# Landing buffers and VectorE copies for two of three expert weights in a mixture-of-experts layer

## The chip, the cores and the metric

One Trainium2 chip, all eight of its cores. Each core takes two of the 16 sequences, with no exchange between the cores. The metric is the device time of the slowest core, in microseconds.

## The reference

Input `x` is 16 sequences of 2048 tokens of width 1024. Per core that is 4096 tokens.

```
x = x + layernorm(attention(layernorm(x)))        # the output is summed over queries: bqk,bqd->bkd
x = x + layernorm(ffn(layernorm(x)))

# ffn, per token t, 16 experts of inner width 512, and one shared expert of 1024:
scores = softmax(xt @ gate_w.T)                   # top 2 of 4 groups, then top 4 of their experts
h1 = xt @ w1[e];  h3 = xt @ w3[e]
y  = sum over the 4 chosen e of  c[t,e] * ((silu(h1) * h3) @ w2[e])
z  = (silu(xt @ ws1) * (xt @ ws3)) @ ws2
```

## The kernel before

It runs attention for both sequences first and converts the experts' weights to bf16 in HBM meanwhile (`wb1`, `wb3`, `wb2`, one megabyte for each expert and weight). Then the second layer runs as a row of *units* (`UNITS`), each a block of 256 tokens:

- six "A" units, the shared expert for the first blocks; beside them VectorE works out which tokens each expert gets (`slots`, `lists`), by small one-hot tiles in a ring of `RS` that TensorE sums
- `RT` = 79 "R" units, the routed ones. The tokens are sorted by expert and filled up to whole blocks, so neighbouring units often have the same expert, and the last units are empty. Since the number is fixed and the fill is not, all 79 are run
- ten "B" units, the shared expert for the other blocks, with the sums and the last layernorm.

For each R unit `i` (unit `n = NA + i`) the engines do the following, each in an order that is written out by hand:

- **TensorE** (`hidden`, `down`, `unit_T`): products with the first weight of `n` (line 859, 32 products of 256 columns), the down products of the unit before, `n - 1` (line 881, 16 of 512 columns), products with the third weight of `n` (line 859 again), with transposes of unit `n + 1` between them (line 750). `hidden` waits for the load of its weight: `t.wait_ge(d_w1 if first else d_w3, 16 * (i + 1))`.
- **ScalarE**: the silu, one half of each eviction of the down products (line 1123), the transposed rows.
- **VectorE**: the chosen expert's weight per token (`pick`, line 1427), the other half of the evictions of unit `n - 1` (`take_y`, line 1448), the products silu x h3 (`muls`, line 1439).
- **GpSimd**: only issues DMAs here, all in one queue: the three weights (`load_w`, line 567), the rows of the tokens (`gather_x`, line 577), and the two accumulations of a unit's results into `zd` in HBM (`add_y`, line 596, 128 rows of 4 KB each).

A weight is loaded through indices `widx`. Where unit `i` has the expert of unit `i - 1`, the indices are pushed out of range by `FAR`, and the load moves nothing, but is issued and completes like any other. Fifteen units bring a new expert, not counting the first. Each weight has one buffer in `RA`: `W1`, `W3`, `W2`. The load of the first weight of `i + 2` waits until TensorE has read that of `i + 1` (`t_h1`); the third is loaded when that of unit `i` has been read (`t_h3`), the second after the down products (`t_y`). An accumulation waits for both halves of its eviction (`s_y`, `v_y`):

```
def add_y(i, h):
    m = 2 * (NA + i) + h
    g.wait_ge(s_y, 4 * NA + 2 * i + h + 1)
    g.wait_ge(v_y, 2 * i + h + 1)
```

Of the kernel before, what the change touches and what calls it, by code (L numbers as in the profile page):

```python
# [26 lines left out]
NT = NB * TT  # L27
# [5 lines left out]
XC = D + 2 * NEXP  # L33
RS = 8

# [6 lines left out]
NA = 6  # L42
# [55 lines left out]
def build():  # L98
# [24 lines left out]
    with contextlib.ExitStack() as ctx:  # L123
# [33 lines left out]
        def sem(name):  # L157
            return ent(nc.semaphore(name))
# [20 lines left out]
        v_mul, v_y, v_z, v_w, v_stc, v_mc = [sem("v_" + n) for n in ("mul", "y", "z", "w", "stc", "mc")]  # L179
        v_wvT, v_wi = sem("v_wvT"), sem("v_wi")  # L180

# [76 lines left out]
        SW1, SW3, SW2 = RX[:, 0:8192], RX[:, 8192:16384], RM  # L258
        W1, W3, W2 = RAb[:, 0:4096], RAb[:, 4096:8192], RAb[:, 8192:12288]
        silu = [RA[:, 6144 + i * 1024:6144 + (i + 1) * 1024] for i in range(2)]  # L260
        ab = [RAb[:, 16384 + i * 2048:16384 + (i + 1) * 2048] for i in range(2)]
# [216 lines left out]
        def _(g):  # L478
# [86 lines left out]
            def load_w(dst, src, i, landed):  # L565

                g.indirect_dma_start(out=dst, out_offset=None, in_=src,  # L567
                                     in_offset=bass.IndirectOffsetOnAxis(ap=col(widx, i), axis=0),
                                     bounds_check=last_w, oob_is_err=False).then_inc(landed, 16)
# [29 lines left out]

            load_w(W1, wb1, 0, d_w1)  # L600
            load_w(W3, wb3, 0, d_w3)
            load_w(W2, wb2, 0, d_w2)
# [4 lines left out]
            gather_x(NA + 2)  # L607
            g.wait_ge(t_h1, 2 * (H0[NA] + 1))
            load_w(W1, wb1, 1, d_w1)
            for i in range(RT):  # L610
                n = NA + i
                if i >= 1:
                    g.wait_ge(t_y, 4 * n)
                    load_w(W2, wb2, i, d_w2)
                    add_y(i - 1, 0)
                    add_y(i - 1, 1)
                if i + 1 < RT:
                    g.wait_ge(t_h3, 2 * (H0[n] + 1))
                    load_w(W3, wb3, i + 1, d_w3)
                if i + 3 < RT:  # L620
                    gather_x(n + 3)
                if i + 2 < RT:
                    g.wait_ge(t_h1, 2 * (H0[n + 1] + 1))
                    load_w(W1, wb1, i + 2, d_w1)
            add_y(RT - 1, 0)
# [8 lines left out]
        def _(t):  # L634
# [202 lines left out]
            def hidden(n, hf, first, js=(0, 1)):  # L837
# [3 lines left out]
                if kind == "R":  # L841
                    t.wait_ge(d_w1 if first else d_w3, 16 * (i + 1))
                elif n == 0 and hf == 0:
                    t.wait_ge(d_sw, 96)
# [323 lines left out]
        def _(v):  # L1168
# [254 lines left out]
            def pick(i):  # L1423
# [6 lines left out]
                ins.then_inc(v_w, 1)  # L1430

            def muls(n, hf):
                hh = H0[n] + hf
                for j in range(2):
                    v.wait_ge(t_h3, 2 * hh + j + 1)
                    v.wait_ge(s_silu, 2 * hh + j + 1)
                    if n >= 2:
                        v.wait_ge(t_y, 4 * (n - 1))
                    v.tensor_tensor(out=ab[n % 2][:, hf * 1024 + j * 512:hf * 1024 + (j + 1) * 512],  # L1439
                                    in0=silu[hh % 2][:, j * 512:(j + 1) * 512], in1=bank(2 + j), op=ALU.mult).then_inc(v_mul, 1)  # L1440
# [103 lines left out]
            slot_run(25, 7)  # L1544
            lists()
            muls(5, 0)
            chosen()
            muls(5, 1)
            for n in range(NA, FIRST_B):
                pick(n - NA)  # L1550
                if n > NA:
                    take_y(n - 1)
                muls(n, 0)
            take_y(FIRST_B - 1)
            for n in range(FIRST_B, NU + 1):
# [47 lines left out]
```

## Time and profile before

| | |
|---|---|
| timed runs | 2308.78, 2327.91, 2393.34 us; median 2327.91 |
| profiled execution | 2307.5 us |
| its span (core 1, the slowest) | 2304.5 us, cores from 2242.8 |
| TensorE matmul, busy | 2106.4 us, 91% |
| VectorE / ScalarE / GpSimd, busy | 872.5 / 823.5 / 816.7 us |
| DMA, whole core | 352.90 MB, mean 153 GB/s |

The span is from the first to the last instruction of the slowest core; the profiled execution's own time lies 3.0 us above it. Busy shares are means over the whole program: attention, the routed units and the end have different limits. A wait that a view shows for an engine counts only where that engine is the one that all others follow, and a wait put down to a DMA names what the transfer writes.

### The profile page before, as it was taken

To read this page: it belongs to the slowest core of one execution; us is meant where nothing else is said; L and a number is where in the kernel's file an instruction comes from. 1 tells how busy PE (TensorE), PEld (TensorE's weight loads), DVE (VectorE), ACT (ScalarE), POOL (GpSimd) and SP (SyncE) were. 2 spreads that over 40 slices of the span, in tenths; PEclk is the share of its full clock that TensorE was granted. 3 is DMA by queue.
4 is the path that set the end of the run, shared out by engine and by line. 5 is a ranking of instruction groups with operands and counts; after the bars stand their busy time and mean duration, and the time that the engine had idled before them with its cause. 6 is when DMAs were issued, how large, how long until landed. Compare 5 with 4: busy or idle time off the path is not lost.

```text
span 2304.5 us, 41872 instructions; the slowest of 8 cores (2242.8 to 2304.5 us)
## 1 busy us (share of the span) xinstructions
PE 2106.4 (91%) x14908; PEld 1397.9 (61%) x14908; DVE 872.5 (38%) x2233; ACT 823.5 (36%) x1120; POOL 816.7 (35%) x700
## 2 busy tenths in 40 slices
PE   4999999989999899998898898899898898899996
PEld 2444445654444567766666666666676676677774
DVE  4611457743145455752222222222222222225544
ACT  3333234521323234223333333333333333335653
POOL 0000001110001010014665666666666666652433
PEclk9999999999999999999999999999999999999998
DMA  7899996757889947318777789877767867415972
GB/s 152 148 115 106 108 164 189 203 109 97 107 97 152 230 161 240 111 58 221 165 169 164 163 164 194 171 160 151 165 133 154 161 119 162 64 29 196 312 252 111
DMA packets 164617, 352.90 MB, mean 153 GB/s; under 512 B 48542, under 2 KB 83374, under 8 KB 158272
## 3 DMA queue, kind: packets, MB, share of 16 engines
q0 software_dynamic: 118608, 215.14, 54.8%
q1 hardware_dynamic: 45808, 135.10, 17.7%
q8 instruction: 124, 2.03, 0.4%
q14 instruction: 77, 0.63, 0.1%
HBM read 493.15 MB, written 192.15 MB: 297 GB/s over the span
## 4 chain that ended last, share of the span: by engine, by line
PE 66%; DMA 18%; issue 6%; POOL 3%; DVE 2%; ACT 2%; SPq 1%; another core or an unknown queue 1%; POOLq 0%; DVEq 0%; ACTq 0%
PE PS L859 25%; PE PS L881 11%; DMA RA<-wb,XNB 10%; PE PS L704 10%; PE PS L719 5%; PE PS L687 5%; PE PS L670 4%; DMA RG<-x 3%; PE PS L750 2%; POOL zd L596 2%; PE PS L738 2%; DMA RA<-Wv 1%; PE PS L815 1%; DMA x1d<-RG 1%; DMA XS<-x 1%
## 5 line engine op out<-in xcount | busy, mean ns | idle before, releaser
L859 PE MATMUL PS<-XS,RA 128*128 128x256 bf16 x5056 | 595.6, 277 | 83.2 <-DMA RA<-wb,XNB 72.9
L859 PEld LDWEIGHTS PS<-XS,RA 128*128 128x128 bf16 x5056 | 494.9, 99 | 154.5 <-issue 91.8
L567 POOL DMA_INDIRECT RA<-wb,XNB x237 | 240.5, 1015 | 373.0 <-issue 107.2
L1058 ACT COPY XS<-PS 128x1024 bf16<-128x1024 bf16 x190 | 192.1, 1011 | 442.8 <-PE PS L750 375.9
L1448 DVE TENSOR_SCALAR RA<-PS,RA 128x512 f32<-128x512 f32 x158 | 118.2, 751 | 500.1 <-PE PS L881 467.5
L881 PE MATMUL PS<-RA 128*128 128x512 bf16 x1264 | 290.1, 379 | 15.3 <-ACT RA L1123 8.7
L1439 DVE TENSOR_TENSOR RA<-RA,PS 128x512 bf16<-128x512 f32 x222 | 151.8, 687 | 372.1 <-PE PS L859 322.8
L596 POOL DMA_INDIRECT zd<-RA,XNB x158 | 252.8, 1600 | 48.4 <-issue 41.5
L719 PE MATMUL PS<-RV,RA 128*128 128x512 bf16 x1024 | 229.1, 383 | 7.0 <-DVE RG L1237 7.0
L1066 ACT ACTIVATE RA<-PS 128x512 f32<-128x512 f32 x222 | 130.6, 597 | 282.7 <-PE PS L859 238.4
L859 PE MATMUL PS<-XS,RX 128*128 128x256 bf16 x2048 | 231.7, 274 | 0.0
L704 PE MATMUL PS<-RX,RG 128*128 128x512 bf16 x1024 | 221.3, 379 | 2.1 <-ACT RG L995 2.1
L881 PEld LDWEIGHTS PS<-RA 128*128 128x128 bf16 x1264 | 121.9, 98 | 153.7 <-issue 27.9
L859 PEld LDWEIGHTS PS<-XS,RX 128*128 128x128 bf16 x2048 | 199.9, 98 | 23.6 <-issue 0.2
L577 POOL DMA_INDIRECT RT<-xn2d,XNB x158 | 162.1, 1026 | 113.3 <-DVE XNB L1413 70.8
L511 POOL DMA_DIRECT2D wb<-w x48 | 38.3, 798 | 418.0 <-PE PS L704 212.7
L719 PEld LDWEIGHTS PS<-RV,RA 128*128 128x128 bf16 x1024 | 101.0, 100 | 124.4 <-issue 12.2
L704 PEld LDWEIGHTS PS<-RX,RG 128*128 128x128 bf16 x1024 | 100.0, 98 | 123.4 <-issue 3.2
L1213 DVE TENSOR_REDUCE smx<-PS 128x1 f32<-128x2048 f32 x32 | 73.3, 2292 | 235.2 <-PE PS L704 235.2
L557 POOL CAST RG<-RG 128x1024 bf16<-128x1024 f32 x32 | 34.2, 1068 | 303.6 <-ACT RG L1024 243.0
L1123 ACT ACTIVATE RA<-PS,RA 128x512 f32<-128x512 f32 x158 | 107.4, 687 | 95.7 <-PE PS L881 83.5
L750 PE MATMUL PS<-identb,RT 128*128 128x128 bf16 x1520 | 116.9, 219 | 13.9 <-ACT XS L1058 6.6
(190 smaller groups left out, 2015.1 us busy)
## 6 DMA issues: line engine op xcount, KB each, us to landing
wb<-w POOLq DMA_DIRECT2D x48, 1024.0 KB, 17.8
RG<-x SPq DMA_DIRECT2D x32, 512.0 KB, 8.7
x1d<-RG SPq DMA_DIRECT2D x32, 512.0 KB, 5.7
RV<-x1d SPq DMA_DIRECT2D x32, 512.0 KB
RG<-zd SPq DMA_DIRECT2D x32, 512.0 KB, 8.3
out<-RV SPq DMA_DIRECT2D x32, 512.0 KB, 6.2
zd<-RG SPq DMA_DIRECT2D x20, 512.0 KB, 8.0
RA<-x SPq DMA_DIRECT2D x16, 512.0 KB, 8.7
```

Of the source, the lines that this page charges most:

```text
L567: g.indirect_dma_start(out=dst, out_offset=None, in_=src, in_offset=bass.IndirectOffsetOnAxis(ap=col(widx, i), axis=0), bounds_check=last_ ...
L577: g.indirect_dma_start(out=Xg[n % 3][:, h * XC:(h + 1) * XC].bitcast(F32), out_offset=None, in_=xn2d, in_offset=bass.IndirectOffsetOnAxis( ...
L596: g.indirect_dma_start(out=zd, out_offset=bass.IndirectOffsetOnAxis(ap=col(lidx, 2 * i + h), axis=0), in_=Y[m % 4], in_offset=None, bounds ...
L704: ins = t.matmul(bank(4 * (qb % 2) + kc), GT[:, dt * S + qb * P:dt * S + (qb + 1) * P], xnT[:, dt * S + kc * CH:dt * S + (kc + 1) * CH], s ...
L719: ins = t.matmul(bank(2 * (kb % 2) + dh), Ab[:, qc * S + kb * P:qc * S + (kb + 1) * P], V[:, qc * D + dh * 512:qc * D + (dh + 1) * 512], s ...
L750: ins = t.transpose(bankb(7)[:, a * P:(a + 1) * P], Xg[n % 3][:, q * XC + a * P:q * XC + (a + 1) * P], identb[:])
L859: ins = t.matmul(bank((0 if first else 2) + j)[:, (gp % 2) * 256:(gp % 2 + 1) * 256], W[:, c0:c0 + P], XT[n % 2][:, a * 256:(a + 1) * 256] ...
L881: ins = t.matmul(bank(y_bank(n, q, dh)), ab[n % 2][:, a * 256 + q * P:a * 256 + (q + 1) * P], W[:, a * D + dh * 512:a * D + (dh + 1) * 512 ...
L1058: s.copy(blocks(XT[n % 2], DS)[:, :, q * P:(q + 1) * P], blocks(bankb(7), DS)).then_inc(s_xT, 1)
L1066: s.activation(silu[hh % 2][:, j * 512:(j + 1) * 512], bank(j), AF.Silu).then_inc(s_silu, 1)
L1439: v.tensor_tensor(out=ab[n % 2][:, hf * 1024 + j * 512:hf * 1024 + (j + 1) * 512], in0=silu[hh % 2][:, j * 512:(j + 1) * 512], in1=bank(2 ...
L1448: v.tensor_scalar(out=Y[m % 4][:, 512:1024], in0=bank(y_bank(n, q, 1)), scalar1=col(wsl, m - 2 * NA), scalar2=None, op0=ALU.mult).then_inc ...
```

## The change

`RS` goes from 8 to 7, which frees the second half of the buffer `RG` for two new landing buffers, `L1` and `L3`. The loads of the first and third weight go there. VectorE copies each into the old place, `W1` or `W3`, once in every R unit, whether the expert is new or not (`copy_first`, `copy_third`). TensorE waits for the copies instead of the loads, the loads wait for the copies instead of the products, and both are issued for unit `i + 2` in turn `i`; so far the third was issued for `i + 1`. The second weight keeps its buffer. Lines below the first change shift: line 567 is 568 now, 577 is 578, 596 is 597, 1427 is 1431, 1439 is 1461 and 1448 is 1470; the copies are lines 1443 and 1452.

```diff
@@ -31,7 +31,7 @@
 ISQ = 1.0 / 32.0
 FAR = 4096
 XC = D + 2 * NEXP
-RS = 8
+RS = 7
 
 
 
@@ -177,7 +177,7 @@
         v_nb, v_vs, v_sta, v_x1, v_stb, v_mb = [sem("v_" + n) for n in ("nb", "vs", "sta", "x1", "stb", "mb")]
         v_lmax, v_ek, v_mm, v_p1, v_pos, v_I, v_idx = [sem("v_" + n) for n in ("lmax", "ek", "mm", "p1", "pos", "I", "idx")]
         v_mul, v_y, v_z, v_w, v_stc, v_mc = [sem("v_" + n) for n in ("mul", "y", "z", "w", "stc", "mc")]
-        v_wvT, v_wi = sem("v_wvT"), sem("v_wi")
+        v_wvT, v_wi, v_c1, v_c3 = sem("v_wvT"), sem("v_wi"), sem("v_c1"), sem("v_c3")
 
         s_setup, s_wvT, s_sd1, s_n1, s_xnT, s_u, s_M, s_G, s_exp = [sem("s_" + n) for n in ("setup", "wvT", "sd1", "n1", "xnT", "u", "M", "G", "exp")]
         s_sda, s_sdb, s_xn2, s_xfT, s_lg, s_lexp = [sem("s_" + n) for n in ("sda", "sdb", "xn2", "xfT", "lg", "lexp")]
@@ -257,6 +257,7 @@
 
         SW1, SW3, SW2 = RX[:, 0:8192], RX[:, 8192:16384], RM
         W1, W3, W2 = RAb[:, 0:4096], RAb[:, 4096:8192], RAb[:, 8192:12288]
+        L1, L3 = RGb[:, 8192:12288], RGb[:, 12288:16384]
         silu = [RA[:, 6144 + i * 1024:6144 + (i + 1) * 1024] for i in range(2)]
         ab = [RAb[:, 16384 + i * 2048:16384 + (i + 1) * 2048] for i in range(2)]
         Y = [RA[:, 10240 + i * 1024:10240 + (i + 1) * 1024] for i in range(4)]
@@ -597,16 +598,19 @@
                                      in_=Y[m % 4], in_offset=None, bounds_check=last_x, oob_is_err=False,
                                      compute_op=ALU.add).then_inc(d_add[j % 4], 16)
 
-            load_w(W1, wb1, 0, d_w1)
-            load_w(W3, wb3, 0, d_w3)
+            g.wait_ge(d_zero, 16 * (NT - 2 * NA))
+            load_w(L1, wb1, 0, d_w1)
+            load_w(L3, wb3, 0, d_w3)
             load_w(W2, wb2, 0, d_w2)
             g.wait_ge(v_idx, 1)
             g.wait_ge(d_pb, 32)
             gather_x(NA)
             gather_x(NA + 1)
             gather_x(NA + 2)
-            g.wait_ge(t_h1, 2 * (H0[NA] + 1))
-            load_w(W1, wb1, 1, d_w1)
+            g.wait_ge(v_c1, 1)
+            load_w(L1, wb1, 1, d_w1)
+            g.wait_ge(v_c3, 1)
+            load_w(L3, wb3, 1, d_w3)
             for i in range(RT):
                 n = NA + i
                 if i >= 1:
@@ -614,14 +618,14 @@
                     load_w(W2, wb2, i, d_w2)
                     add_y(i - 1, 0)
                     add_y(i - 1, 1)
-                if i + 1 < RT:
-                    g.wait_ge(t_h3, 2 * (H0[n] + 1))
-                    load_w(W3, wb3, i + 1, d_w3)
+                if i + 2 < RT:
+                    g.wait_ge(v_c1, i + 2)
+                    load_w(L1, wb1, i + 2, d_w1)
                 if i + 3 < RT:
                     gather_x(n + 3)
                 if i + 2 < RT:
-                    g.wait_ge(t_h1, 2 * (H0[n + 1] + 1))
-                    load_w(W1, wb1, i + 2, d_w1)
+                    g.wait_ge(v_c3, i + 2)
+                    load_w(L3, wb3, i + 2, d_w3)
             add_y(RT - 1, 0)
             add_y(RT - 1, 1)
 
@@ -839,7 +843,7 @@
                 kind, i = UNITS[n]
                 hh = H0[n] + hf
                 if kind == "R":
-                    t.wait_ge(d_w1 if first else d_w3, 16 * (i + 1))
+                    t.wait_ge(v_c1 if first else v_c3, i + 1)
                 elif n == 0 and hf == 0:
                     t.wait_ge(d_sw, 96)
                 if hf == 0 and first:
@@ -1429,6 +1433,24 @@
                                                  accum_out=col(wsl, 2 * i + h))
                 ins.then_inc(v_w, 1)
 
+            def copy_first(i):
+
+                v.wait_ge(d_w1, 16 * (i + 1))
+                if i == 0:
+                    v.wait_ge(t_av, NT)
+                else:
+                    v.wait_ge(t_h1, 2 * (H0[NA + i - 1] + 1))
+                v.tensor_copy(W1, L1).then_inc(v_c1, 1)
+
+            def copy_third(i):
+
+                v.wait_ge(d_w3, 16 * (i + 1))
+                if i == 0:
+                    v.wait_ge(t_av, NT)
+                else:
+                    v.wait_ge(t_h3, 2 * (H0[NA + i - 1] + 1))
+                v.tensor_copy(W3, L3).then_inc(v_c3, 1)
+
             def muls(n, hf):
                 hh = H0[n] + hf
                 for j in range(2):
@@ -1543,14 +1565,20 @@
             muls(4, 1)
             slot_run(25, 7)
             lists()
+            copy_first(0)
             muls(5, 0)
             chosen()
+            copy_third(0)
             muls(5, 1)
             for n in range(NA, FIRST_B):
                 pick(n - NA)
+                if n + 1 < FIRST_B:
+                    copy_first(n + 1 - NA)
                 if n > NA:
                     take_y(n - 1)
                 muls(n, 0)
+                if n + 1 < FIRST_B:
+                    copy_third(n + 1 - NA)
             take_y(FIRST_B - 1)
             for n in range(FIRST_B, NU + 1):
                 for p, (turn, _, kind) in enumerate(PAIRS):
```

GpSimd in the routed stretch, one turn before. `wb1`, `wb3` and `wb2` are the three weights in HBM, `xn2d` the rows of the tokens, `zd` the sums:

```order
L567 DMA RA<-wb1,XNB 128x4096 [waits t_h1]
L567 DMA RA<-wb2,XNB 128x4096 [waits t_y]
L596 DMA zd<-RA,XNB 4096x1024 [waits s_y,v_y,d_add2,d_add3]
L596 DMA zd<-RA,XNB 4096x1024 [waits s_y,v_y]
L567 DMA RA<-wb3,XNB 128x4096 [waits t_h3]
L577 DMA RT<-xn2d,XNB 128x528 [waits t_x,v_w]
```

And the same turn now:

```order
L568 DMA RG<-wb3,XNB 128x4096 [waits v_c3]
L568 DMA RA<-wb2,XNB 128x4096 [waits t_y]
L597 DMA zd<-RA,XNB 4096x1024 [waits s_y,v_y,d_add2,d_add3]
L597 DMA zd<-RA,XNB 4096x1024 [waits s_y,v_y]
L568 DMA RG<-wb1,XNB 128x4096 [waits v_c1]
L578 DMA RT<-xn2d,XNB 128x528 [waits t_x,v_w]
```

The first and the third weight's loads have changed places around the accumulations and the rows: it is now the first weight's load that stands right behind the two accumulations.

VectorE in the routed stretch, one turn before. `pick` (two rows), `take_y` (two rows), `muls`:

```order
L1427 SCALAR_TENSOR_TENSOR RA<-RT,RA 128x16 [waits d_xg2]
L1427 SCALAR_TENSOR_TENSOR RA<-RT,RA 128x16
L1448 TENSOR_SCALAR RA<-PS,RA 128x512 [waits t_y,d_add2,v_w]
L1448 TENSOR_SCALAR RA<-PS,RA 128x512 [waits t_y,d_add3,v_w]
L1439 TENSOR_TENSOR RA<-RA,PS 128x512 [waits t_h3,s_silu,t_y] x2
```

And now:

```order
L1431 SCALAR_TENSOR_TENSOR RA<-RT,RA 128x16 [waits d_xg0]
L1431 SCALAR_TENSOR_TENSOR RA<-RT,RA 128x16
L1443 COPY RA<-RG 128x4096 [waits d_w1,t_h1]
L1470 TENSOR_SCALAR RA<-PS,RA 128x512 [waits t_y,d_add2,v_w]
L1470 TENSOR_SCALAR RA<-PS,RA 128x512 [waits t_y,d_add3,v_w]
L1461 TENSOR_TENSOR RA<-RA,PS 128x512 [waits t_h3,s_silu,t_y] x2
L1452 COPY RA<-RG 128x4096 [waits d_w3,t_h3]
```

The copy of the first weight stands ahead of the evictions and waits for its load; that of the third stands behind the products.

## Rows read from the trace of the kernel before

**Rows 1.** The page's first line.
```profile
span 2304.5 us, 41872 instructions; the slowest of 8 cores (2242.8 to 2304.5 us)
```
**Rows 2.** The page's chain that ended last, shares of the span.
```profile
PE 66%; DMA 18%; issue 6%; POOL 3%; DVE 2%; ACT 2%; SPq 1%; another core or an unknown queue 1%; POOLq 0%; DVEq 0%; ACTq 0%
PE PS L859 25%; PE PS L881 11%; DMA RA<-wb,XNB 10%; PE PS L704 10%; PE PS L719 5%; PE PS L687 5%; PE PS L670 4%; DMA RG<-x 3%; PE PS L750 2%; POOL zd L596 2%; PE PS L738 2%; DMA RA<-Wv 1%; PE PS L815 1%; DMA x1d<-RG 1%; DMA XS<-x 1%
```
**Rows 3.** Waits of TensorE: us in total, times, longest.
```profile
PE PS L859 <- DMA RA<-wb,XNB: 72.9, 39, 4.0
```
**Rows 4.** Instructions of lines 859 and 596: ns min/median/max, first and last start.
```profile
L859 PE MATMUL PS<-XS,RA x5056: 269/273/421, 1027.9 to 2063.7; 128*128 128x256 bf16 x195
...
L596 POOL DMA_INDIRECT zd<-RA,XNB x158: 1547/1599/1642, 1054.0 to 2073.4; - x158
```
**Rows 5.** Timeline, two starts of first-weight products: start, us, instruction.
```profile
1499.98 3.66 PE L859 MATMUL PS<-XS,RA 128*128 128x256 bf16 x32
...
1511.32 3.66 PE L859 MATMUL PS<-XS,RA 128*128 128x256 bf16 x32
```
**Rows 6.** Timeline, TensorE behind the longest wait: [idle before <- releaser].
```profile
1253.68 5.22 PE L859 MATMUL PS<-XS,RA 128*128 128x256 bf16 x32 [3.98 <-DMA RA<-wb,XNB]
```
**Rows 7.** Timeline, GpSimd in a unit without a new expert.
```profile
1883.71 1.64 POOL L596 DMA_INDIRECT zd<-RA,XNB  x1 [0.27 <-issue]
1885.62 1.59 POOL L596 DMA_INDIRECT zd<-RA,XNB  x1 [0.27 <-issue]
1887.48 1.05 POOL L567 DMA_INDIRECT RA<-wb,XNB  x1 [0.27 <-issue]
```
**Rows 8.** Stretches: us, TensorE busy, its granted clock, DMA share, GB/s.
```profile
1236.50:1240.50 4.00, 4.00 (x41) 1.00 0.78 266
1241.00:1247.00 6.00, 5.95 (x49) 1.00 1.03 173
1885.80:1893.20 7.40, 7.40 (x60) 1.00 1.03 169
1893.20:1895.60 2.40, 1.58 (x18) 1.00 0.67 147
2013.00:2064.00 51.00, 50.23 (x429) 1.00 0.14 33
```
**Rows 9.** DMA from 1883 to 1895 us: busy tenths in 40 slices, and packets by size.
```profile
DMA  0001000009900002899999999999989999994744
...
DMA packets 830, 1.59 MB, mean 132 GB/s; under 512 B 448, under 2 KB 448, under 8 KB 829
```
**Rows 10.** Timeline, TensorE in the unit of rows 7.
```profile
1894.28 3.65 PE L859 MATMUL PS<-XS,RA 128*128 128x256 bf16 x32 [0.82 <-DMA RA<-wb,XNB]
```
**Rows 11.** Timeline, another unit: GpSimd's first accumulation, TensorE's third-weight products.
```profile
1269.42 1.62 POOL L596 DMA_INDIRECT zd<-RA,XNB  x1 [0.27 <-issue]
...
1280.49 3.65 PE L859 MATMUL PS<-XS,RA 128*128 128x256 bf16 x32 [1.32 <-DMA RA<-wb,XNB]
```
**Rows 12.** Instructions of four VectorE lines: ns min/median/max, first and last start.
```profile
L1221 DVE TENSOR_SCALAR RV<-RV,smx x32: 485/486/745, 218.6 to 722.7; 128x1024 bf16<-128x1024 bf16 x32
L1393 DVE TENSOR_SCALAR RG<-XNB,RV x128: 205/245/469, 941.8 to 1008.3; 128x128 f16<-128x128 f16 x128
L1502 DVE COPY RT<-PS x4: 692/692/692, 26.7 to 40.0; 128x1024 bf16<-128x1024 bf16 x4
L1448 DVE TENSOR_SCALAR RA<-PS,RA x158: 741/751/753, 1050.2 to 2071.7; 128x512 f32<-128x512 f32 x158
```
**Rows 13.** The stretch of the accumulations: busy PE, PEld, DVE, ACT, POOL; clock, DMA share, GB/s.
```profile
1054.00:2002.00 948.00, 846.88 (x6927) 635.62 (x6926) 220.77 (x577) 325.91 (x432) 597.35 (x505) 0.98 0.77 158
```
**Rows 14.** Timeline, GpSimd's first accumulation of an earlier unit.
```profile
1239.04 1.62 POOL L596 DMA_INDIRECT zd<-RA,XNB  x1 [0.27 <-issue]
```
**Rows 15.** Timeline, the one VectorE scaling of line 1221 beside GpSimd's DMA issues.
```profile
719.33 1.49 POOL L549 DMA_DIRECT2D RX<-ws  x2
...
720.33 0.74 DVE L1221 TENSOR_SCALAR RV<-RV,smx 128x1024 bf16<-128x1024 bf16 x1
```

## The prediction

> **What bounds the kernel now.** I read the spans of the cores first, then the chain of waits, TensorE's waits, and the timelines of two or three units in the middle of the routed stretch, because the change touches nothing else. Core 1 is the slowest [rows 1]. The reader is to see in the chain that TensorE has 66% of it and DMA 18%, of which the expert weights landing in `RA` are 10 points; line 859, the products that read W1 and W3, is the largest single line [rows 2]. TensorE's own waits say the same in time: 72.9 us in 39 waits, 4.0 us at the longest, for `RA<-wb,XNB` [rows 3]. That is what the change is aimed at.
>
> The routed stretch is 1027.9 to 2063.7 us, 79 units [rows 4]. A unit that waits for nothing takes 11.34 us: its first-weight products start at 1499.98 and those of the next one at 1511.32 [rows 5]. 79 of these are 896 us, so the stretch loses 140 us. Apart from the 73 us of waits there are their echoes: after an idle of 3.98 us the 32 products took 5.22 us instead of 3.66 [rows 5, 6].
>
> What makes a load late is read from one unit without a new expert. GpSimd issues the two accumulations of a unit at 1883.71 and 1885.62 and the third weight's load at 1887.48 [rows 7]. The DMA engines are idle until 1885.8, and then full (share 1.03) until 1893.2 [rows 8]. Of the 830 packets between 1883 and 1895 only one is as large as a weight row (8 KB) [rows 9], so the load at 1887.48 was a skipped one: its expert had not changed, and all its indices point outside. Still TensorE waited for it until 1894.28 [rows 10]. So a load that moves nothing completes only when the two accumulations ahead of it in the same queue have landed. That is 10.57 us after the first accumulation was issued. I found the same at 1269.42 to 1280.49, 11.07 us [rows 11]. At present this hurts little, since the load is needed two thirds of a unit later, and nothing that the accumulations need stands behind it in less than two units.
>
> **The change part by part.**
>
> *TensorE.* The waits on DMA go, in their present form, for -73 us; the slow products behind the long ones go with them, nine at 1.6 us, some -14 us (an estimate from 5.22 less 3.66; I counted nine such runs in the timeline). In their place products wait for VectorE's copies.
>
> *The copies.* 2 x 79 on VectorE, 128x4096 bf16. No such copy is in the trace. The nearest rows are the tensor_scalar of bf16 within SBUF: 0.486 us for 1024 columns, 0.245 for 128 [rows 12]. Their slope, 0.27 ns a column, gives 0.486 + 3072 x 0.27 = 1.3 us. The other end is the copy out of PSUM, 0.692 us for 1024 [rows 12]: four of them are 2.8 us. Nothing there can come out below zero, since the copies are new work. I take 1.3, as the row from SBUF is the nearer one. VectorE has room: 221 us busy in 948 now [rows 13]; 2.6 us a unit more is 205 us. By itself that costs nothing.
>
> The Trainium skill, "VectorE: DVE Perf Modes", section "Side-by-side: where the cycles go for N=2048 bf16", has a copy of 2048 columns at 693 ns in its fastest mode and 1224 ns in the one below. Doubling the streamed part would make 1.2 us here; the sum would stay as it is.
>
> *The order on VectorE, which decides.* In a turn VectorE now does: copy of the first weight for the next unit, then the two evictions of the unit before (`take_y`), then the products. The copy waits for its load. The load of that buffer is issued on GpSimd right behind the two accumulations of the unit before. And the next accumulation waits for `take_y` (v_y). So there is a ring of one turn: accumulation issued, both landed and the load behind them complete, copy, first eviction, next accumulation. Its length:
> - first accumulation's issue to the load's completion seen by an engine: 10.57 and 11.07 where TensorE waited for it, which are the late ones. The early end: the accumulations of the unit whose first is issued at 1239.04 [rows 14] had moved their data by 1247.0 (share 1.03 from 1241 [rows 8]), 8.0 us after; with 0.5 us for completion, half of what lies between 1893.2 and 1894.28 [rows 8, 10], 8.5. I take 10.3; bounds 8.5 and 11.1.
> - the copy 1.3 (to 2.8)
> - the first eviction, 0.75 [rows 12]
> - release of GpSimd, 0.3, from the 0.27 us before each issue [rows 7].
>
> Sum 12.65 us; bounds 10.85 (then TensorE's 11.34 rules) and 13.45, or 14.95 with the slow copy.
>
> GpSimd itself is no limit: 597 us busy in the 948 us of 73 units [rows 13] and 0.27 ahead of each of seven issues make 10.1 us a unit, and the second weight's load is issued while the ring waits.
>
> Only units that carry rows are in the ring. The quiet end from 2013 on (DMA share 0.14 against 0.77 [rows 8, 13]) is made of empty units. The accumulations run from 1054.0 to 2073.4 [rows 4]; those behind 2002 are (2073.4 - 2002) / 11.34 = 6, so 73 units are in the ring and fill 1054 to 2002, 948 us, 13.0 us each. After the change 73 x 12.65 = 923 us before experts change.
>
> *New experts, 15 of them.* A load that really moves 1 MB takes 4.0 us at share 0.78 and 266 GB/s [rows 8], say 3.5 us. The first weight's is inside the ring: +3.5. The third and second weight's fall into the time in which the queue would be empty: copy, eviction, release and 2.1 us until an issue shows as traffic, 4.45 to 4.75 us, of which gathered rows take 2.4 x 0.67 = 1.6 [rows 8]; each overshoots by about 0.35. Together 4.2 x 15 = 63 us. In all 986 against 948: +38 us.
>
> *Edits at about nothing.* The ring of slot tiles goes from 8 to 7: one of its parts is 0.245 us [rows 12] and VectorE builds ahead of TensorE; a tile's eight parts would be some 2 us if one such wait came open, and I take 0. The first copy stands ahead of the products of block 5 and may hold them 1.3 us; I book 1 us. The wait for the zero rows stands ahead of loads that are needed only at 1027.9; I book nothing, at most the 1 us of an issue. If VectorE falls behind with the copy of the third weight, 4.4 us behind the ring's first copy against TensorE's 7.5, it is still early.
>
> *The sum.* 2304.5 + 38 + 1 = 2343.5 us of span. The profiled execution took 2307.5, 3.0 around its span, so 2346.5. The three timed runs have a median of 2327.9, 20.4 higher; I add the same 39 us to it: **2367 us**. The fastest core is now 62 us ahead [rows 1]; such cores should lose more than core 1, since the ring is equally long on all.
>
> **The rivals.**
>
> *The waits go and nothing comes (chance 0.14).* For it: TensorE's 73 us are real, and all 39 waits name this tile. Against it: the completion behind accumulations shown above. It needs that completion some 9.0 us after the issue, so that the ring stays under 11.34. Gain 73 + 14: 2241 us.
>
> *The ring is there but short (0.20).* Completion at about 9.5 us makes 11.85: 73 x 11.85 + 63 = 928, -20 us: 2309 us.
>
> *VectorE and GpSimd hold each other up (0.18).* The place is the first copy beside the second weight's issue, and the third's beside an accumulation's. Once in the trace a VectorE operation of this kind lay beside the issue of a DMA on GpSimd: it took 0.74 instead of 0.49 us [rows 12, 15]. That is +0.25 and would be +18 us at each turn, inside my range. If instead one waits for the whole of the other, 1.0 us in the ring, this is 73 us more: 2440 us. It decides from 0.1 us a turn on, as the forecast is 7 us from the 2% line. The Trainium skill, "SBUF — State Buffer", section "SBUF: two separate sides", says that the shared port pair is an exclusive lock held for the full instruction. By that rule the 2440 us would follow; the row above shows a quarter of a microsecond.
>
> *A slow copy (0.05).* 2.8 us: 1.5 us more in 73 turns, +110 us, 2477 us.
>
> **How the numbers follow.** The forecast, a ring of 12.65 us, has 0.43; the rivals have 0.14, 0.20, 0.18 and 0.05. A run of this kernel can tell about 2% from no change, 46 us. Faster by more: the first rival, and nothing else, 0.14. Slower by more: the last two (0.23) and the part of the forecast with a ring of 12.8 us or more, 0.20: 0.43. Within 2%: 0.43. The range goes from 2290 (the short ring with a margin, the full gain left out) to 2440.
>
> **What would show it.** In the profile after: no wait of line 859 on DMA, but about 1.3 us a turn on VectorE's first copy; turns of about 12.6 us also where no expert is new; VectorE's copies of 1.3 us with their idle time put down to DMA `RG<-wb,XNB`; GpSimd's accumulations waiting for VectorE's eviction; about the same spans on all cores. Turns of 11.34 us would prove the ring wrong. A copy above 2 us, or GpSimd's issues grown by a microsecond, would prove one of the last rivals.

## The result, and the profile after

The changed kernel takes 2367.2 us (median of 4 runs, 2359.3 to 2487.9), the one before 2319.9 (4 runs, 2308.8 to 2393.3): a ratio of 1.022, 95% interval 1.014 to 1.029. It is slower: the interval lies clear of no change, but it leaves open whether the loss is above or below 2%. The profiled execution took 2359.6 us against 2307.5. In some runs of each kernel one die has a lower granted clock and longer spans; such runs don't count in the ratios and among the times of the experiments, and where few others remain I compare the spans of the other die's cores.

The cores of the two profiled executions, us from the first to the last instruction:

| core | 0 | 1 | 2 | 3 | 4 | 5 | 6 | 7 |
|---|---|---|---|---|---|---|---|---|
| before | 2300.3 | 2304.5 | 2268.8 | 2267.1 | 2242.8 | 2258.3 | 2246.9 | 2267.6 |
| after | 2357.3 | 2333.4 | 2358.0 | 2350.3 | 2355.0 | 2353.5 | 2341.9 | 2355.5 |

Before, they lie 62 us apart, after, 25. Core 1 lost 29 us, core 4 112 us. Something of the same length on all cores has taken the place of what differed.

The page's first line and its chain, as [rows 1, 2]:

```profile
span 2358.0 us, 42175 instructions; the slowest of 8 cores (2333.4 to 2358.0 us)
...
PE 50%; DMA 23%; issue 10%; POOL 7%; DVE 7%; SPq 1%; ACT 1%; DVEq 1%; POOLq 0%; ACTq 0%
PE PS L863 13%; DMA RG<-wb,XNB 11%; PE PS L708 9%; PE PS L885 8%; PE PS L723 5%; PE PS L691 5%; POOL zd L597 4%; PE PS L674 4%; DMA RT<-xn2d,XNB 4%; DMA RG<-x 2%; DVE RA L1470 2%; DMA RA<-wb,XNB 2%; PE PS L742 2%; PE PS L754 2%; DMA RA<-Wv 1%
```

TensorE's part fell from 66% to 50%. The landing buffers (`RG<-wb,XNB`) have 11%, and the accumulations (`zd`, L597) and VectorE's eviction (L1470) are in the chain. These are the links of a ring.

Waits of TensorE, of VectorE and of GpSimd on core 2 (us in total, times, longest), as [rows 3]:

```profile
PE PS L754 <- DMA RT<-xn2d,XNB: 136.6, 46, 6.3
...
PE PS L885 <- DMA RA<-wb,XNB: 10.6, 9, 2.3
...
PE PS L863 <- DVE RA L1443: 2.2, 3, 0.9
```
```profile
DVE RA L1443 <- DMA RG<-wb,XNB: 632.1, 76, 13.6
```
```profile
POOL zd L597 <- DVE RA L1470: 211.8, 63, 7.9
```

No product with the first or third weight waits for a DMA any more; 72.9 us of [rows 3] are gone. In their place TensorE waits 136.6 us at the transposes of the gathered token rows. VectorE waits at 76 of its 79 first copies, and GpSimd at 63 of the accumulations for VectorE.

Two turns of the ring on core 2 (timeline: start, us, instruction, [idle before <- releaser]). The load that the second copy waits for is the one issued at 1821.84:

```profile
1814.27 1.23 DVE L1443 COPY RA<-RG 128x4096 bf16<-128x4096 bf16 x1 [10.88 <-DMA RG<-wb,XNB]
1815.41 1.40 DVE L1470 TENSOR_SCALAR RA<-PS,RA 128x512 f32<-128x512 f32 x2
...
1816.45 0.61 PE L754 MATMUL PS<-identb,RT 128*128 128x128 bf16 x8 [3.59 <-DMA RT<-xn2d,XNB]
...
1816.89 5.32 PE L863 MATMUL PS<-XS,RA 128*128 128x256 bf16 x32
1817.06 1.61 POOL L597 DMA_INDIRECT zd<-RA,XNB  x1 [5.26 <-DVE RA L1470]
1818.86 1.23 DVE L1452 COPY RA<-RG 128x4096 bf16<-128x4096 bf16 x1 [0.85 <-DMA RG<-wb,XNB]
1818.98 2.55 POOL L597 DMA_INDIRECT zd<-RA,XNB  x1 [0.31 <-issue]
...
1821.84 1.06 POOL L568 DMA_INDIRECT RG<-wb,XNB  x1 [0.31 <-issue]
...
1826.74 1.23 DVE L1443 COPY RA<-RG 128x4096 bf16<-128x4096 bf16 x1 [6.46 <-DMA RG<-wb,XNB]
1827.88 1.40 DVE L1470 TENSOR_SCALAR RA<-PS,RA 128x512 f32<-128x512 f32 x2
1829.53 2.24 POOL L597 DMA_INDIRECT zd<-RA,XNB  x1 [0.70 <-DVE RA L1470]
```

From 1817.06 the reader can follow the ring once around: accumulation, 9.68 us until the copy starts, 1.14 until the eviction starts, 1.65 until the next accumulation, 12.47 in all. A unit that waits for nothing takes 11.34 [rows 5]. The products behind the wait are slow again (5.32 us for 32, 3.66 otherwise), as in [rows 6].

The lengths of the parts, from source rows of core 2 (ns min/median/max, first and last start) and two groups of the page (busy, mean ns):

```profile
L1443 DVE COPY RA<-RG x79: 1226/1227/1472, 1010.8 to 2102.0; 128x4096 bf16<-128x4096 bf16 x79
```
```profile
L597 POOL DMA_INDIRECT zd<-RA,XNB x158: 1547/1617/2662, 1048.9 to 2127.0; - x158
```
```profile
L597 POOL DMA_INDIRECT zd<-RA,XNB x158 | 298.3, 1888 | 246.2 <-DVE RA L1470 211.8
L1443 DVE COPY RA<-RG 128x4096 bf16<-128x4096 bf16 x79 | 97.9, 1240 | 643.6 <-DMA RG<-wb,XNB 632.1
```

The accumulations lasted from 1054.0 to 2073.4 on the slowest core before [rows 4], 1019 us, and last 1078 now.

### The profile page after: what moved, and what is told of

Read it like the earlier page. It is cut to its first block, busy times and chain, and to the rows that moved or that the text cites. A ratio compares the mean times of both kernels' runs of the same rounds, so it can differ in the third digit from the quotient of the medians.

```text
span 2358.0 us, 42175 instructions; the slowest of 8 cores (2333.4 to 2358.0 us)
## 1 busy us (share of the span) xinstructions
PE 2106.3 (89%) x14735; PEld 1405.2 (60%) x14908; DVE 1038.8 (44%) x2391; ACT 828.7 (35%) x1120; POOL 884.3 (38%) x700
## 4 chain that ended last, share of the span: by engine, by line
PE 50%; DMA 23%; issue 10%; POOL 7%; DVE 7%; SPq 1%; ACT 1%; DVEq 1%; POOLq 0%; ACTq 0%
PE PS L863 13%; DMA RG<-wb,XNB 11%; PE PS L708 9%; PE PS L885 8%; PE PS L723 5%; PE PS L691 5%; POOL zd L597 4%; PE PS L674 4%; DMA RT<-xn2d,XNB 4%; DMA RG<-x 2%; DVE RA L1470 2%; DMA RA<-wb,XNB 2%; PE PS L742 2%; PE PS L754 2%; DMA RA<-Wv 1%
## 5 line engine op out<-in xcount | busy, mean ns | idle before, releaser
L863 PE MATMUL PS<-XS,RA 128*128 128x256 bf16 x5056 | 608.1, 281 | 2.2 <-DVE RA L1443 2.2
L863 PEld LDWEIGHTS PS<-XS,RA 128*128 128x128 bf16 x5056 | 503.6, 101 | 72.1 <-issue 2.8
L597 POOL DMA_INDIRECT zd<-RA,XNB x158 | 298.3, 1888 | 246.2 <-DVE RA L1470 211.8
L1443 DVE COPY RA<-RG 128x4096 bf16<-128x4096 bf16 x79 | 97.9, 1240 | 643.6 <-DMA RG<-wb,XNB 632.1
L885 PE MATMUL PS<-RA 128*128 128x512 bf16 x1185 | 270.3, 381 | 15.5 <-DMA RA<-wb,XNB 10.6
L754 PE MATMUL PS<-identb,RT 128*128 128x128 bf16 x1520 | 123.5, 228 | 142.1 <-DMA RT<-xn2d,XNB 136.6
L723 PE MATMUL PS<-RV,RA 128*128 128x512 bf16 x995 | 222.8, 382 | 7.3 <-DVE RG L1241 5.6
L568 POOL DMA_INDIRECT RG<-wb,XNB x158 | 167.8, 1062 | 119.6 <-issue 103.7
L578 POOL DMA_INDIRECT RT<-xn2d,XNB x158 | 168.2, 1064 | 116.8 <-DVE XNB L1417 69.0
L754 PEld LDWEIGHTS PS<-identb,RT 128*128 128x128 bf16 x1520 | 102.7, 102 | 177.9 <-issue 155.7
L1217 DVE TENSOR_REDUCE smx<-PS 128x1 f32<-128x2048 f32 x32 | 73.3, 2292 | 235.2 <-PE PS L708 235.2
```

What stands on the lines that cost most here:

```text
L568: g.indirect_dma_start(out=dst, out_offset=None, in_=src, in_offset=bass.IndirectOffsetOnAxis(ap=col(widx, i), axis=0), bounds_check=last_ ...
L578: g.indirect_dma_start(out=Xg[n % 3][:, h * XC:(h + 1) * XC].bitcast(F32), out_offset=None, in_=xn2d, in_offset=bass.IndirectOffsetOnAxis( ...
L597: g.indirect_dma_start(out=zd, out_offset=bass.IndirectOffsetOnAxis(ap=col(lidx, 2 * i + h), axis=0), in_=Y[m % 4], in_offset=None, bounds ...
L723: ins = t.matmul(bank(2 * (kb % 2) + dh), Ab[:, qc * S + kb * P:qc * S + (kb + 1) * P], V[:, qc * D + dh * 512:qc * D + (dh + 1) * 512], s ...
L754: ins = t.transpose(bankb(7)[:, a * P:(a + 1) * P], Xg[n % 3][:, q * XC + a * P:q * XC + (a + 1) * P], identb[:])
L863: ins = t.matmul(bank((0 if first else 2) + j)[:, (gp % 2) * 256:(gp % 2 + 1) * 256], W[:, c0:c0 + P], XT[n % 2][:, a * 256:(a + 1) * 256] ...
```

## The experiments

All are edits of the changed kernel except e8, which edits the one before. None leaves out a part of the computation. The line of one instruction differs between them (the products with the first and third weight: L861 to L864). "A turn" is the time between the first accumulations of two units, averaged over some 50 to 70 turns from the starts in the timeline; "the stretch" is the time from the first accumulation of all to the last. The runs are from three chips, none of them known to be that of the result above, so where "the kernel before" is named beside an experiment, it was run on the same chip.

**e1: VectorE takes the evictions first.**

```diff
-                if n + 1 < FIRST_B:
-                    copy_first(n + 1 - NA)
                 if n > NA:
                     take_y(n - 1)
+                if n + 1 < FIRST_B:
+                    copy_first(n + 1 - NA)
                 muls(n, 0)
```

> Edit to the changed kernel: in each routed turn VectorE does the two evictions of the unit before (take_y) ahead of the copy of the first weight, not behind it. Nothing else. Theory of the ring (accumulation, load behind it, copy, eviction, next accumulation, one turn long): the ring now closes only over two turns, 2 x 11.34 us against some 19 us of length, so it stops setting the pace. Turns without a new expert go from about 13.3 us (mean of all turns 14.0 to 14.3 in the profile after) to 11.4 to 12.0; the time falls by 70 to 130 us, to 2230 to 2290, below the kernel before. Rival, copies and DMA issues holding each other up: both are still there as often as in the changed kernel, so 2340 to 2370. Rival, the copies' mere presence on VectorE or more traffic: no change either.

Measured: the one run of five that counts took 2289.7 us, its cores 2259.6 to 2288.1, 70 us below the changed kernel. It is not below the kernel before (2286.4 to 2317.3 us), as I had expected it to be. In its profile GpSimd's accumulations follow each other without a wait for VectorE. Core 4, timeline:

```profile
1492.59 1.62 POOL L597 DMA_INDIRECT zd<-RA,XNB  x1 [0.30 <-issue]
...
1503.32 1.38 DVE L1443 COPY RA<-RG 128x4096 bf16<-128x4096 bf16 x1 [0.40 <-DMA RG<-wb,XNB]
1503.97 2.20 POOL L597 DMA_INDIRECT zd<-RA,XNB  x1 [0.30 <-issue]
```

This turn has 11.38 us, TensorE's own 11.34. The mean of all turns on core 4 fell from 13.90 to 12.87 us, that of the turns under 14 us from 12.9 to 12.1. Both copies and the landing buffers are still there, only the order of two calls is another. So the loss is in the link copy -> eviction -> accumulation. TensorE's largest wait that remains is that of the transposes for their rows, 53.7 us on core 4.

**e2 and e12: the first weight's load goes ahead of the accumulations.** The same kernel, run on two chips.

```diff
                     load_w(W2, wb2, i, d_w2)
-                    add_y(i - 1, 0)
-                    add_y(i - 1, 1)
                 if i + 2 < RT:
                     g.wait_ge(v_c1, i + 2)
                     load_w(L1, wb1, i + 2, d_w1)
+                if i >= 1:
+                    add_y(i - 1, 0)
+                    add_y(i - 1, 1)
```

> Edit to the changed kernel: GpSimd issues the load of the first weight for unit i + 2 ahead of the two accumulations of the turn, not behind them; VectorE's order stays as it is (copy ahead of the evictions). This cuts the ring at its other end: the load no longer has to wait in the queue for the accumulations of the same turn. Theory of the ring: as in e1, 2230 to 2300; the accumulation is issued one load issue (1.3 us) later, which takes part of it back. Rival, mutual hold-up of copies and issues: 2340 to 2370. If e1 is fast and e2 is not, the eviction behind the copy costs by VectorE's order alone and the load's place in the queue is not the cause.

> e2 again, word for word the same kernel, to see whether its core 1 (2328 to 2341 us in three runs, the others 2214 to 2272) belongs to the program or to that session. If it belongs to the program, core 1 is again at 2320 to 2345, with many short idle stretches on TensorE put down to its own issue (56.8 us in 113 waits in e2). If to the session, it is at 2235 to 2280.

Measured: e2 took 2340.2, 2343.2 and 2366.0 us (ratio to before 1.022, 1.004 to 1.041), e12 2338.0 in the one run of four that counts (2268.4 to 2278.7 before). So the metric missed the 2230 to 2300 that I expected of e2, and is worse than before. But most cores are far below the changed kernel. Spans of e2, then of e12:

```profile
core 0: 2256.9 us, clock 0.984
core 1: 2338.6 us, clock 0.968
core 2: 2237.6 us, clock 0.979
core 3: 2268.1 us, clock 0.983
...
die 1 (median of its cores): 2239.2 us, clock 0.978
```
```profile
core 5: 2296.8 us, clock 0.981
core 6: 2248.3 us, clock 0.981
core 7: 2336.4 us, clock 0.975
die 0 (median of its cores): 2226.1 us, clock 0.982
```

That cuts the ring at another link, and the turns fall to 12.2 us on cores 4 to 7 of e2. The slowest core waits for something else. TensorE's largest wait on core 1 of e2, and on core 7 of e12:

```profile
PE PS L864 <- issue: 56.8, 113, 1.4
```
```profile
PE PS L864 <- issue: 60.8, 138, 1.3
```

These are gaps of about half a microsecond inside a group of 32 products, in which no semaphore is waited for; on core 1 of the kernel before there are 8 of them, 5.9 us. The slow core is not bound to the program: it was core 1 in e2, and core 7 in e12. What makes these gaps was not found.

**e3 and e4: the first copy, or the third, is done twice.**

```diff
+                own.after(v.tensor_copy(W1, L1))
                 v.tensor_copy(W1, L1).then_inc(v_c1, 1)
```

e4 has the same line with `W3, L3` in `copy_third`.

> Edit to the changed kernel: the copy of the first weight is done twice, one after the other. Output unchanged. Theory of the ring: the copy is a link of it, so each of 73 turns grows by the copy's 1.23 us and about 0.1 us of wait between, +97 us, 2440 to 2475. Theory that the copy is hidden and something else holds the turn: +0 to +15 us.

> Edit to the changed kernel: the copy of the third weight is done twice. Output unchanged. Theory of the ring: this copy stands behind evictions and products and is no link, so +0 to +15 us by itself. Theory of the mutual hold-up: it is this copy that lies beside the issue of the accumulations (their issue takes 1.89 us on the mean in the profile after, 1.60 before, and their traffic starts 2.75 us after the issue instead of 2.15), so twice of it holds back the accumulation once more: +0.6 to 1.2 us a turn, +45 to +90 us.

Measured, e3: 2444.2, 2446.4, 2466.4 us, ratio 1.067 (1.049 to 1.085). Cores 4 to 7 of its profile have 2423 to 2440 against 2342 to 2356, some 80 us more. Turns grew from 13.9 to 15.2 us. The stretch of these four cores grew by 91 us on the mean, 1158 against 1067, where 97 were expected; it begins 11 us earlier in e3, so the spans show less of it. Core 4, timeline, the second copy adding 1.33 us to the ring:

```profile
1841.51 1.23 DVE L1443 COPY RA<-RG 128x4096 bf16<-128x4096 bf16 x1 [6.27 <-DMA RG<-wb,XNB]
1842.84 1.23 DVE L1444 COPY RA<-RG 128x4096 bf16<-128x4096 bf16 x1
1843.98 1.40 DVE L1471 TENSOR_SCALAR RA<-PS,RA 128x512 f32<-128x512 f32 x2
1845.63 2.21 POOL L597 DMA_INDIRECT zd<-RA,XNB  x1 [0.70 <-DVE RA L1471]
```

Measured, e4: 2376.5 and 2408.2 us. In the profiled run core 3 stands out with 2406.6; cores 4 to 7 have 2353 to 2361 against 2342 to 2356, some 6 us more. The spans show too little here as well: the stretch begins 10 us earlier in e4 and is 17 us longer (means of the four cores, 1084 against 1067), a little over the 15 that I had allowed. Core 4, first and last accumulation in e3, in e4 and in the changed kernel:

```profile
L597 POOL DMA_INDIRECT zd<-RA,XNB x158: 1546/1615/2668, 1035.6 to 2199.5; - x158
```
```profile
L597 POOL DMA_INDIRECT zd<-RA,XNB x158: 1546/2306/2663, 1045.7 to 2128.2; - x158
```
```profile
L597 POOL DMA_INDIRECT zd<-RA,XNB x158: 1546/1618/2666, 1056.1 to 2123.9; - x158
```

Yet GpSimd was held up much more. Core 4, accumulations in e4, then in the changed kernel:

```profile
L597 POOL DMA_INDIRECT zd<-RA,XNB x158 | 349.8, 2214 | 192.9 <-DVE RA L1471 157.3 <-issue 29.2 <-ACT RA L1127 5.6
```
```profile
L597 POOL DMA_INDIRECT zd<-RA,XNB x158 | 296.3, 1875 | 238.5 <-DVE RA L1470 204.2 <-DVE RA L1431 17.5 <-issue 10.7
```

54 us more in the issues left 17 us in the stretch, about a third. A doubled copy costs nearly its whole length in the ring, and outside it a small part, far less than the 45 to 90 us of the rival.

**e5: both orders, e1 and e2 together.**

> Both edits of e1 and e2 on the changed kernel: VectorE evicts ahead of the first copy, and GpSimd issues the first weight's load ahead of the accumulations. Theory of the ring: the ring was cut by either one, so the second cut adds little. e1 cores without disturbance lay at 2247 to 2290 us, e2 at 2214 to 2272 (its core 1 at 2328 to 2341, not explained). Expected per core 2215 to 2275, and the program 2240 to 2290. But the load's wait for the copy now stands ahead of the accumulations on GpSimd, and the copy behind the evictions, so the accumulations come later than in e2 by up to 1.2 us: if GpSimd's queue matters, e5 is 10 to 40 us slower than e2. If core 1 is again 80 us behind the others, that belongs to the early load; in e1 it did not show.

Measured: 2267.8 and 2294.8 us, ratio to before 1.002 (0.987 to 1.017). In the profile die 1 has 2232 to 2248, turns are 12.3 to 12.6 us. Cores 0 and 1 are the slowest (2275 and 2292), core 1 with 16.3 us of the gaps seen in e2. The loss is gone, and no gain is to be seen.

**e6 and e7: one half of the change alone.** e6 lands only the third weight aside, e7 only the first; the other one's load, wait and place are those of before. Core of e6 and of e7:

```diff
+                    g.wait_ge(t_h1, 2 * (H0[n + 1] + 1))
+                    load_w(W1, wb1, i + 2, d_w1)
...
-                    t.wait_ge(v_c1 if first else v_c3, i + 1)
+                    t.wait_ge(*((d_w1, 16 * (i + 1)) if first else (v_c3, i + 1)))
```
```diff
+                if i + 1 < RT:
+                    g.wait_ge(t_h3, 2 * (H0[n] + 1))
+                    load_w(W3, wb3, i + 1, d_w3)
...
-                    t.wait_ge(v_c1 if first else v_c3, i + 1)
+                    t.wait_ge(*((v_c1, i + 1) if first else (d_w3, 16 * (i + 1))))
```

> The third weight's half of the change alone (with RS = 7): landing buffer and copy for the third weight; the first weight lands where products read it, waits for t_h1 and TensorE for the load, as before the change. The third weight's copy stands behind the products and its load behind the accumulations and the rows. Theory of the ring: no link from this copy back to the next accumulation within a turn, so no slow turns; and most of TensorE's 73 us of DMA waits go, as the late one was mostly the third weight's. 2230 to 2280 us, cores 2200 to 2260. Rival, any copy or landing buffer costs what the change cost: 2340 or more.

> The first weight's half alone (with RS = 7): landing buffer and copy ahead of the evictions for the first weight, its load right behind the accumulations; the third weight as before the change. Theory of the ring: the ring is all there, so 2330 to 2380 us, turns of 13 to 14.5 us, nothing won. Without the third copy beside the accumulations their issue should be back at 1.60 us on the mean (1.89 with it), which may give up to 0.6 us a turn back, 2310 to 2340. Rival, the third weight's copy is what costs: 2250 to 2290.

Measured, e6: 2302.0 and 2331.7 us, ratio 1.017 (1.001 to 1.034); cores of die 1 2274 to 2288 in the profile. The turns under 14 us have a median of 11.3 us: there is no ring. But it is slower than I expected. TensorE on core 5:

```profile
PE PS L862 <- DMA RA<-wb,XNB: 78.9, 16, 6.6
```
```profile
1714.05 1.00 POOL L568 DMA_INDIRECT RG<-wb,XNB  x1 [0.27 <-issue]
1715.32 1.00 POOL L568 DMA_INDIRECT RA<-wb,XNB  x1 [0.27 <-issue]
```
```profile
1727.67 2.72 PE L862 MATMUL PS<-XS,RA 128*128 128x256 bf16 x12 [6.22 <-DMA RA<-wb,XNB]
```

16 long waits, about one for each of 15 new experts. The first weight's load now stands right behind the third's, so 2 MB in a row are on the way when an expert changes. In the rows above the first weight is complete 12.35 us after its issue at 1715.32, and the products wanted it after 6.1.

Measured, e7: neither of its two runs (2448.5 and 2530.7 us) counts. Cores 2 to 7 of the profile have 2352 to 2379 us, turns are 14.1 to 14.3 us: the ring is all there, and no turn is won back by the shorter issues. GpSimd's issues are as short as before, core 4:

```profile
L597 POOL DMA_INDIRECT zd<-RA,XNB x158 | 253.3, 1603 | 190.5 <-DVE RA L1468 154.2 <-issue 18.6 <-PE PS L752 8.5
```

So the first weight's half alone makes the loss, without any lengthened accumulation.

**e8: the kernel before with a ring of seven slot tiles** (`RS = 8` becomes `RS = 7`).

> The kernel before with RS = 7 instead of 8, nothing else. Expected from the prediction's booking: 0 to 2 us, the time of the kernel before. If the smaller ring of slot tiles were part of the loss, the first routed products would start later than at 1020 to 1034 us on the cores.

Measured: 2290.8 us in the one run that counts, cores 2253.8 to 2289.2. The kernel before had 2271.7, 2279.7 and 2281.8 on the same chip, 2308.8 on another. The routed products start at 1013.8 to 1046.3 us, on cores 6 and 7 later than the 1034 that I had named (1041.9 and 1046.3). But e7, with the same ring of seven, has them at 1016.9 to 1025.7, and the stretch of e8 is no longer than before (970 to 998 us against 966 to 1019). Nothing here speaks against the 0 that I booked, though a single run can't rule out some microseconds.

**e9, e10, e11: the token rows go ahead too.** e9 is e2 with `gather_x(n + 3)` also ahead of `add_y`; e10 adds the order of e1; e11 puts the first weight's load and the rows even ahead of the second weight's. Core of e9:

```diff
                     gather_x(n + 3)
+                if i >= 1:
+                    add_y(i - 1, 0)
+                    add_y(i - 1, 1)
```

> e2 with one more step: on GpSimd the rows of the tokens (gather_x, two issues) go ahead of the two accumulations too. Order of a turn: second weight, first weight, rows, accumulations, third weight. In e2 TensorE still waits for these rows 39 to 47 us on the cores of the second die, as they stand behind the accumulations. Theory of the queue (what stands behind an accumulation completes 10 us after it): these waits go, the accumulations come 2.6 us later but nothing within a turn hangs on them. 20 to 45 us less than e2: cores 2190 to 2240. Rival, the queue is full anyway and the wait only moves to the second or third weight: no change against e2.

> e9 with the order of e1 on VectorE (evictions ahead of the first copy). Cuts the ring twice. e5 was not faster than e2 on the second die (2220 to 2256 against 2215 to 2256), since the load's issue waits for a later copy. Expected 0 to 20 us slower than e9 on the cores without disturbance, and no core 80 us behind the others.

> e9 with the second weight's load moved behind the first weight's load and the rows, right ahead of the accumulations, so that the first weight's load goes out as soon as its copy is done. The second weight's load is then issued up to 2 us later, for which TensorE waits where the expert is new (now 5 to 7 us in all). Expected within 15 us of e9, on either side: GpSimd no longer waits for the down products ahead of the first load, but the second weight's waits grow by up to 15 x 1.5 us.

Measured: the lowest runs that count are 2392.7 (e9), 2375.8 (e10) and 2357.5 us (e11), all far above the 2268.4 to 2278.7 of the kernel before. In each one die is quick, and e9's is about where I expected it: 2229.5 to 2253.4 us in e9 (2208.7 to 2241.3 in its profile), 2228.0 to 2256.0 in e10, 2216.1 to 2255.5 in e11. In e9 and e11 the odd cores of the other die are the slow ones, at hardly a lower clock; in e10, of which I had expected no such core, core 5 had 2374.2 us. TensorE on core 5 of e9 (2412.1 us), and on core 3 (2208.7):

```profile
PE PS L864 <- issue: 140.0, 235, 1.6
```
```profile
PE PS L886 <- DMA RA<-wb,XNB: 35.6, 17, 4.1
```

On core 3 the largest wait is no longer that of the transposes; on core 5 the gaps seen in e2 have grown to 140 us. None of the kernels that I ran is clearly below the one before in the metric.

## Why the prediction came out as it did

*TensorE's waits for its weights go.* Right: 72.9 us to 0. But the waits did not turn into 1.3 us a turn for VectorE's copy, as I wrote. That wait is 2.2 us in all. The ring holds TensorE at another door: the rows of a unit are gathered through the same GpSimd queue, behind the accumulations and the first weight's load, so they land last (1816.45, after the copy of 1814.27), and 136.6 us are booked at the transposes. This step of the prediction failed; which door it is does not change the sum, since the ring sets the pace.

*The copies.* 1.3 us forecast, 1.24 measured. The Trainium skill, "VectorE: DVE Perf Modes", section "Side-by-side: where the cycles go for N=2048 bf16", gave an estimate of 1.2. By that, the trace agrees: the median is 1.227.

*The ring.* It is shown by e1 and e2, which cut it at two different links, by e3, which lengthens it, and by e7, which has it without the third copy. The forecast was worked out from core 1. Its terms there, on those of the first 70 turns that are shorter than 14 us (about those without a new expert), means worked out from the starts and ends of the accumulations, copies and evictions in the timeline:

| link | forecast | core 1 | core 2 |
|---|---|---|---|
| accumulation to start of copy | 10.3 | 9.9 | 9.7 |
| copy | 1.3 | 1.25 | 1.26 |
| to the end of the first eviction | 0.75 | 0.6 | 0.6 |
| to the next accumulation | 0.3 | 1.1 | 1.2 |
| turn | 12.65 | 12.8 | 12.8 |

The completion came 0.4 to 0.6 us sooner than I had it and the release 0.8 to 0.9 later. The two nearly cancel, and that the turn came within 0.2 us is owed to that. The release is the larger miss: I took the gap between two issues for it.

*New experts.* 63 us forecast. On core 1 the mean of 72 turns is 13.73 us against 12.83 for the short ones: 65 us. On core 2 it is 14.08 of 70 turns against 12.78: 91 us. The term fits the core from which it came, and was too small for the one that is now the slowest. One reading behind it was loose: nothing moved from 1886.3 to 1887.5, as the digits of [rows 9] show, so the DMA engines were full from 1887.5 on and not from 1885.8. That leaves the ring's first term as it is, since it was read from issue to TensorE's start.

*The stretch and the span.* For the accumulations I had 1019 + 38 = 1057 us; they last 1054 on core 1 (1048.3 to 2102.4) and 1078 on core 2. Core 1's span is 2333.4 us, 10 below the 2343.5 of the forecast, 6 of them because its accumulations begin earlier; the slowest core's is 2358.0, 15 above. The miss of the sum is in the unspoken step that core 1 stays the slowest. I had written that the faster cores lose more (29 us on core 1, 112 on core 4: so it was), but not taken from it that the slowest of eight nearly equal cores lies above the one that I counted.

*The median.* The change cost 47 us by the medians and 52 by the profiled executions, where I had 39. That 2367 was met to less than a microsecond is luck: the cost was 8 us larger than forecast, and the median of before came out 8 us lower with a fourth run.

*The rivals.* That the waits just go falls with the profile. The short ring needed a completion of 9.5 us; it was 9.7 to 9.9, and the release took that gain back. The slow copy falls with 1.24 us. The mutual hold-up is real and was priced wrongly. The second accumulation issued beside the third copy takes 2.55 us instead of 1.6: 0.95 more, where 1.11 of the copy were left (1818.98 to 1820.09). It is so in every such row of core 2: 15 of the 158 accumulations were issued while a copy was running, and each took 1.45 us and what was left of the copy (2.16 to 2.66 us in all), while the 78 with no copy beside them took 1.55 to 1.64 (beside the other 65 a copy began, and they took 1.58 to 2.55). These rows agree with the Trainium skill, "SBUF — State Buffer", section "SBUF: two separate sides", by which one of the two waits out the whole of the other. On average the issue has 1.89 us instead of 1.60. Yet the ring hardly grows by it: e4 has 54 us more of it for 17 us of stretch, and e7 has none of it and turns that are no shorter. The step from "an instruction waits" to "the ring is longer by as much" was the wrong one in this rival, not the lock. My reading, which no run isolates, is that the two accumulations' data keep the DMA engines busy beyond that issue in any case.

## What to carry to other kernels

A buffer that decouples a load from its reader adds a waiting instruction to the copying engine; look at what is queued behind that instruction, and whether the load itself is queued behind something that needs it. If so, the turn is the sum of the links, and it can be worked out before a run: here 12.65 against 12.8 us, with two of its terms off by some half a microsecond and more, in opposite directions. Put the eviction that releases others ahead of a copy that waits: one swap of two calls was worth 70 us of 2360 here.

## What was unexpected in the hardware's behaviour

The release of GpSimd by VectorE took 0.95 us (median) after the end of the first eviction, which is all that the wait names. In the turn above the accumulation at 1829.53 starts 0.25 us after both evictions end (1829.28), and 0.23 to 0.25 us is what nearly all such waits on cores 1 and 2 show. In all of them the two evictions run back to back, so the rows can't tell whether it is the second that holds it, and it was not tried.

With a load ahead of the accumulations, TensorE had many gaps of about half a microsecond inside product groups, up to 251 in one core (e11, 115.0 us on core 7). They are found on the cores of one die, most on its odd ones: in e12 20.8, 39.7, 12.4 and 60.8 us on cores 4 to 7, in e9 60.6, 140.0, 58.7 and 118.5, at granted clocks of 0.971 to 0.982. e2 is the same kernel as e12 and has them on the other die, 19.0, 56.8, 2.8 and 34.7 us on cores 0 to 3. The load's place does not alone make them: the changed kernel has 29 of them, 15.3 us, on its core 7, and e4 has 66, 37.0 us, on core 3, the one that stands out there. The cores with most of them are those that lose the metric; that they cost all of what the quick cores gained is not shown, and their cause stays open.
